# Key index and first gathers taken into the projection's last tiles, an earlier split of x, and expert ranking placed behind products

**Profiler page.** One profiled execution on the slowest core, in us unless ns is written; L12 is line 12 of the kernel. 1 busy time (PEld: TensorE's weight loads), 2 busy tenths in 40 slices (PEclk: granted clock), 3 DMA queues, 4 the chain that ended last, 5 costly groups with the idle time before them and its releaser, 6 DMA issues. The chain is left out here.

```text
span 2057.4 us, 27968 instructions
## 1 busy us (share of the span) xinstructions
PE 1822.9 (89%) x10085; PEld 1381.7 (67%) x10085; DVE 1376.4 (67%) x2456; ACT 945.6 (46%) x1783; POOL 796.2 (39%) x669
## 2 busy tenths in 40 slices
PE   6778786499999999997999279999999999999997
PEld 3466564255555555552676279999999999898986
DVE  7378784466655656561699497677776777677764
ACT  4222221155555555554344312565565555455553
POOL 0244444666666666632000012333443333333432
PEclk9899898599999999998999689999999999999999
DMA  9344445533333343321786632688888788888884
GB/s 331 116 164 144 164 143 162 123 85 87 90 83 88 85 94 84 87 61 61 260 292 225 214 85 56 197 266 258 267 256 251 234 274 247 235 253 234 251 235 81
DMA packets 172273, 356.08 MB, mean 173 GB/s; under 512 B 22788, under 2 KB 76038, under 8 KB 160456
## 3 DMA queue, kind: packets, MB, share of 16 engines
q1 hardware_dynamic: 145000, 287.94, 43.9%
q0 software_dynamic: 25600, 57.70, 13.8%
q10 hardware_dynamic: 1536, 8.66, 1.0%
HBM read 248.23 MB, written 103.69 MB: 171 GB/s over the span
## 5 line engine op out<-in xcount | busy, mean ns | idle before, releaser
L749 DVE TENSOR_REDUCE c_mx<-c_unit 128x2 f32<-128x832 f32 x256 | 253.2, 1021 | 210.9 <-PE c_unit L916 210.3
L836 ACT ACTIVATE c_e<-c_ps 128x512 f32<-128x512 f32 x416 | 244.6, 602 | 241.3 <-PE c_ps L930 213.8
L1529 DVE TENSOR_TENSOR f_w_low<-f_raw,f_w_high 128x704 fp32r<-128x704 f32 x256 | 228.4, 938 | 48.5 <-ACT f_w_high L1660 48.5
L708 POOL TENSOR_TENSOR c_es<-c_e 128x512 f32<-128x512 f32 x128 | 163.8, 1299 | 168.9 <-ACT c_e L836 168.9
L701 POOL DMA_INDIRECT c_rows<-kv_scratch,c_rowidx x208 | 199.0, 957 | 60.1 <-issue 57.6
L1660 ACT CAST f_w_high<-f_raw 128x704 fp32r<-128x704 f32 x256 | 185.7, 783 | 47.4 <-PE f_up L1736 47.4
L1496 POOL DMA_INDIRECT out<-f_y,f_row_at x64 | 115.9, 1811 | 215.5 <-DMA out<-f_y,f_row_at 99.8
L1481 POOL TENSOR_TENSOR f_xs_low<-f_xraw,f_xs_high 128x512 fp32r<-128x512 f32 x32 | 47.0, 1468 | 350.6 <-ACT f_xs_high L1652 350.6
L930 PE MATMUL c_ps<-c_q,c_kt 104*128 104x512 f32 x384 | 170.8, 458 | 5.6 <-ACT c_e L836 3.2
L1736 PE MATMUL f_up<-f_sup_high,f_xs_high 128*128 128x352 f32 x512 | 131.8, 339 | 41.8 <-DVE f_sup_low L1519 29.0
L1680 ACT ACTIVATE f_silu<-f_up 128x352 f32<-128x352 f32 x128 | 59.5, 464 | 232.4 <-PE f_up L1736 232.4
(11 more groups left out here) (224 smaller groups left out, 4409.0 us busy)
## 6 DMA issues: line engine op xcount, KB each, us to landing
f_raw<-w SPq DMA_DIRECT2D x64, 1408.0 KB, 6.7
f_raw<-w SPq DMA_DIRECT2D x64, 512.0 KB, 7.1
kv_scratch<-b_kvrow SPq DMA_DIRECT2D x32, 512.0 KB, 3.2
c_q<-qh_scratch SPq DMA_DIRECT2D x64, 256.0 KB, 5.2
f_raw<-w SPq DMA_DIRECT2D x64, 192.0 KB, 7.6
a_x<-x SPq DMA_DIRECT2D x8, 1024.0 KB, 9.6
xnt_scratch<-a_xt ACTq DMA_DIRECT2D x8, 1024.0 KB, 6.9
b_x<-xnt_scratch SPq DMA_DIRECT2D x8, 1024.0 KB, 6.1
```

The lines of the kernel that those rows point to most:

```text
L708: nc.gpsimd.tensor_tensor(es[:, u, j], e[:, u, j], e[:, u, 4 + j], ALU.add).then_inc(added, 1)
L749: nc.vector.tensor_reduce(mx[:, h, 2 * m:2 * m + 2, j], unit_of("scores", g, h, p)[:, :, 0:SLOTS], AX_X, ALU.max).then_inc(s1_read, 1)
L836: nc.scalar.activation(e[:, tt % 2, n], ps[at % 2][:], ACT.Exp, scale=SCALE).then_inc(exp_done, 1)
L1529: nc.vector.tensor_tensor(w13[1][:, at], raw13[:, r % 2, k], w13[0][:, at].bitcast(F32), ALU.subtract).then_inc(w13_low, 1)
```

**Starting point.**

| what | us |
|---|---|
| median of 3 runs | 2059.8 |
| the profiled execution: its time | 2059.24 |
| its span | 2057.4 |
| TensorE, VectorE, ScalarE, GpSimd busy in the span | 1822.9, 1376.4, 945.6, 796.2 |
| projection: last key rows issued for the store | 350.56 |
| attention: first transfer issued, first transpose of keys | 355.35, 382.77 |
| feed-forward: first transfer issued, first matmul | 1150.31, 1175.39 |
| TensorE busy from 1230 to 1290, and from 1290 to 1350 | 60.00, 60.00 |
| TensorE busy from 1600 to 2057 | 431.53 of 457 |

**Reference program.**

```python
h = layernorm(x)
q, k, v = rope(h @ Wq + bq), rope(h @ Wk + bk), h @ Wv + bv
idx = top_k(sigmoid(h @ Wr + br).T, int(1024 * 0.4))          # 409 keys for each batch and head
probs = softmax(where(mask(idx), q @ k.T / sqrt(32), -inf))
x = x + (probs @ v) @ Wo + bo
g = layernorm(x)
gates, experts = top_k(softmax(g @ gate_w.T), 6)
routed = sum(gates * (silu(g @ w1.T) * (g @ w3.T)) @ w2.T)    # of the 6 experts of a token
shared = (silu(g @ sw1.T) * (g @ sw3.T)) @ sw2.T
x = x + routed + shared
```

**Modification.** In the projection, the four chunks of the next x are split in a block's first three tiles and not one in each tile. The halves of the key ranking are merged in tile 26 and not in tile 30; the row numbers are computed there, transposed by TensorE into a bank of their own, and cast to the row index in tile 27. GpSimd issues the 13 gathers of the first group from tile 28 on, three in a tile, into tiles that outlive the stage. The keys no longer pass through DRAM, and the zeroing of the key tile and its constant rows move to the start of the projection; the attention stage loads only the identity and q before its keys. In the feed-forward stage, the expert values and the token table are loaded behind the shared weights, the table is awaited behind the low parts of these weights, each ranking round follows the products of its step, two rounds no longer precede the first step, and 20 instead of 17 shared steps come before the first expert.

```diff
+class KeysAhead:
...
+        self.rowidx = ctx.enter_context(nc.sbuf_tensor("ahead_rowidx", [P, groups, self.PIECES], U32))
+        self.rows = ctx.enter_context(nc.sbuf_tensor("ahead_rows", [P, 2, self.PIECES, P], F32))
+        self.kt = ctx.enter_context(nc.sbuf_tensor("ahead_kt", [P, 2, 4, self.KTW], F32R))
...
+    def gather(self, nc, t, g, n):
+
+        nc.gpsimd.indirect_dma_start(self.rows[:, g % 2, n], None, t["kv"][0:(g * 4 // HEADS + 1) * S * KV_HEADS], bass.IndirectOffsetOnAxis(self.rowidx[:, g, n:n + 1], 0)).then_inc(self.gathered[g % 2], 16)
...
+    MERGE = TILES - 6
+    SPLIT_AT = ((0, 1), (2,), (3,), ())
...
+            sp.dma_start(pick_rows[KeysAhead.MAXROW:P], t["pick_rows"]).then_inc(base_in, 16)
+            sp.dma_start(base[:], t["kv_base"]).then_inc(base_in, 16)
...
-                if n == TILES - 4:
+                if n == MERGE - 1:
...
             store(TILES - 1)
-            sp.wait_ge(kept, 2)
-            sp.dma_start(t["keys"], keys[:]).then_inc(keys_stored, 16)
...
+            dve.wait_ge(base_in, 32)
+            dve.wait_ge(kt_zeroed, 1)
+            for s in range(2):
+                nc.vector.tensor_copy(ahead.kt[KeysAhead.MAXROW:P, s], pick_rows[KeysAhead.MAXROW:P]).then_inc(kt_picked, 1)
...
-                upto = min(ROUNDS, -(-ROUNDS * (n + 1) // (TILES - 6)))
+                upto = min(ROUNDS, -(-ROUNDS * (n + 1) // (MERGE - 1)))
...
-                if n == TILES - 2:
+                if n == MERGE:
...
-                    nc.vector.tensor_tensor(keys[:, 0:TOPK], early_key[:], late_key[:], ALU.add).then_inc(kept, 1)
+                    nc.vector.tensor_tensor(early_key[:], early_key[:], late_key[:], ALU.add).then_inc(merged, 1)
+                    dve.wait_ge(merged, 6)
+                    nc.vector.tensor_scalar(keyf[:, 0:TOPK], early_key[:], float(KV_HEADS), base[:, 0:1], ALU.mult, ALU.add).then_inc(kept, 1)
                     dve.wait_ge(kept, 1)
-                    nc.vector.tensor_copy(keys[:, TOPK:], keys[:, TOPK - 1:TOPK].broadcast_to([ROWS, LISTED - TOPK])).then_inc(kept, 1)
+                    nc.vector.tensor_copy(keyf[:, TOPK:], keyf[:, TOPK - 1:TOPK].broadcast_to([ROWS, LISTED - TOPK])).then_inc(kept, 1)
+                if n == MERGE + 1:
+
+                    dve.wait_ge(key_turned, 1)
+                    for c in range(ahead.FULL):
+                        nc.vector.tensor_copy(ahead.rowidx[:, :, c:4 * ahead.FULL:ahead.FULL], pk[:, c * ROWS:(c + 1) * ROWS].rearrange("p (g j) -> p g j", j=4)).then_inc(ahead.indexed, 1)
+                    for j in range(4):
+                        nc.vector.tensor_copy(ahead.rowidx[j * DH:(j + 1) * DH, :, ahead.PIECES - 1],
+                                              pk[0:DH, ahead.FULL * ROWS:(ahead.FULL + 1) * ROWS].rearrange("p (g j) -> p g j", j=4)[:, :, j]).then_inc(ahead.indexed, 1)
...
-                    split(a + 1, jj)
+                    for k in SPLIT_AT[jj]:
+                        split(a + 1, k)
...
+            nc.gpsimd.memset(ahead.kt[:].bitcast(F32), 0.0).then_inc(kt_zeroed, 1)
             for n in range(TILES):
                 a, jj = divmod(n, PER)
                 if a + 1 < HALVES:
                     if jj == 0 and a >= 1:
 
                         pool.wait_ge(kv_projected, PER * a)
-                    low_x(a + 1, jj)
+                    for k in SPLIT_AT[jj]:
+                        low_x(a + 1, k)
                 if n:
                     low_k(n - 1)
                 rotate(n)
+                if n == MERGE + 2:
+
+                    pool.wait_ge(ahead.indexed, ahead.FULL + 4)
+                    for u in range(2):
+                        pool.wait_ge(kv_stored[u], 16 * (S // P // 2))
+                if n >= MERGE + 2:
+                    for piece in range(3 * (n - MERGE - 2), 3 * (n - MERGE - 1)):
+                        ahead.gather(nc, t, 0, piece)
             low_k(TILES - 1)
+            for piece in range(3 * (TILES - MERGE - 2), ahead.PIECES):
+                ahead.gather(nc, t, 0, piece)
...
+                if n == MERGE:
+
+                    pe.wait_ge(kept, 2)
+                    for c in range(ahead.FULL):
+                        nc.tensor.transpose(pk[:, c * ROWS:(c + 1) * ROWS], keyf[:, c * P:(c + 1) * P], ident[0:ROWS, 0:ROWS])
+                    nc.tensor.transpose(pk[0:DH, ahead.FULL * ROWS:(ahead.FULL + 1) * ROWS], keyf[:, ahead.FULL * P:], ident[0:ROWS, 0:ROWS]).then_inc(key_turned, 1)
...
-            sp.dma_start(keyu[:], t["keys"]).then_inc(key_in, 16)
-            sp.dma_start(base[:], t["kv_base"]).then_inc(key_in, 16)
             sp.dma_start(ident[:], t["ident"]).then_inc(consts, 16)
-            sp.dma_start(pick_rows[MAXROW:P], t["pick_rows"]).then_inc(consts, 16)
...
-            nc.gpsimd.memset(kt[:].bitcast(F32), 0.0).then_inc(set_up, 1)
...
-            pool.wait_ge(indexed, FULL + 4)
...
-            for g in range(2):
-                gather(g, 0, PIECES)
+            gather(1, 0, PIECES)
...
-            dve.wait_ge(key_in, 32)
-            nc.vector.tensor_copy(keyf[:], keyu[:]).then_inc(keyf_step, 1)
-            dve.wait_ge(keyf_step, 1)
-
-            nc.vector.tensor_scalar(keyf[:], keyf[:], float(KV_HEADS), base[:, 0:1], ALU.mult, ALU.add).then_inc(keyf_step, 1)
-            dve.wait_ge(key_turned, 1)
-            for c in range(FULL):
-                nc.vector.tensor_copy(rowidx[:, :, c:4 * FULL:FULL], pout[:, c * ROWS:(c + 1) * ROWS].rearrange("p (g j) -> p g j", j=4)).then_inc(indexed, 1)
-            for j in range(4):
-                nc.vector.tensor_copy(rowidx[j * DH:(j + 1) * DH, :, PIECES - 1],
-                                      pout[0:DH, FULL * ROWS:(FULL + 1) * ROWS].rearrange("p (g j) -> p g j", j=4)[:, :, j]).then_inc(indexed, 1)
-
             def move_v(g):
                 s = g % 2
...
-            pe.wait_ge(consts, 32)
-            pe.wait_ge(keyf_step, 2)
-            for c in range(FULL):
-                nc.tensor.transpose(pout[:, c * ROWS:(c + 1) * ROWS], keyf[:, c * P:(c + 1) * P], ident[0:ROWS, 0:ROWS])
-            nc.tensor.transpose(pout[0:DH, FULL * ROWS:(FULL + 1) * ROWS], keyf[:, FULL * P:], ident[0:ROWS, 0:ROWS]).then_inc(key_turned, 1)
-            pe.wait_ge(indexed, FULL + 4)
-            pe.wait_ge(keyf_step, 4)
...
-    BEFORE = 17
+    BEFORE = 20
...
+            sp.dma_start(ident[:], t["ident"]).then_inc(consts, 16)
+            load2(0, t["sw2"][0])
+            load2(1, t["sw2"][1])
             for half in range(2):
                 sp.dma_start(order[half * EXPERTS:(half + 1) * EXPERTS],
                              t["order"][:, 2 * half:2 * half + 2].rearrange("e b u s -> e (b u s)")).then_inc(order_in, 16)
-            load2(0, t["sw2"][0])
-            sp.dma_start(ident[:], t["ident"]).then_inc(consts, 16)
-            load2(1, t["sw2"][1])
...
-                if 0 <= i < ROUNDS - 2:
-                    rank(i + 2)
                 if here:
                     multiply(i)
                 if 1 <= i <= STEPS:
                     low_ht(i - 1)
-                if i == ROUNDS - 3:
+                if i < ROUNDS:
+                    rank(i)
+                if i == ROUNDS - 1:
                     list_tokens()
                     find_rows()
...
-            dve.wait_ge(consts, 48)
-            nc.vector.tensor_copy(token_at[:], token_row[:]).then_inc(padded, 2)
...
-            for n in range(2):
-                rank(n)
+            dve.wait_ge(consts, 48)
+            nc.vector.tensor_copy(token_at[:], token_row[:]).then_inc(padded, 2)
...
-            pe.wait_ge(consts, 48)
...
+                if i == ROUNDS:
+                    pe.wait_ge(listed, 2)
+                    nc.tensor.transpose(px[:, 0:P], lists[:], ident[:]).then_inc(list_turned, 1)
                 if i >= 2:
                     fall(i - 2)
-                if i == ROUNDS - 3:
-                    pe.wait_ge(listed, 2)
-                    nc.tensor.transpose(px[:, 0:P], lists[:], ident[:]).then_inc(list_turned, 1)
```

More of the change, by code:

```diff
@@ L93, in split_bias, with __init__ @@
             vector.tensor_copy(part[:, 1], rest[:, 1]).then_inc(self.step, 1)
+class KeysAhead:
+    FULL = TOPK // P
+    PIECES = 4 * FULL + 1
+    MAXROW = 3 * DH
+    KTW = 640
+    def __init__(self, nc, ctx):
+        groups = B * HEADS // 4
+        self.rowidx = ctx.enter_context(nc.sbuf_tensor("ahead_rowidx", [P, groups, self.PIECES], U32))
+        self.rows = ctx.enter_context(nc.sbuf_tensor("ahead_rows", [P, 2, self.PIECES, P], F32))
+        self.kt = ctx.enter_context(nc.sbuf_tensor("ahead_kt", [P, 2, 4, self.KTW], F32R))
+        self.indexed = ctx.enter_context(nc.semaphore("ahead_indexed"))
+        self.gathered = [ctx.enter_context(nc.semaphore(f"ahead_gathered{s}")) for s in range(2)]
+    def gather(self, nc, t, g, n):
```

(52 more changed lines are left out.)

**After the run.** The kernel now needs 2.9% less time.

The changed kernel takes 1997.92 us (median of 4 runs, 1994.53 to 2001.45), where the kernel before took 2058.34 us beside it. The ratio is 0.971, with a 95% interval of 0.9654 to 0.9767: about 60 us faster. The kernel before was run again beside the experiments, with medians of 2059.97 and 2054.65 us, so a difference between medians of two sets is known to some 5 us; where the ratios to the kernel before give another size, it is given too.

The account below looks back on a forecast made before the run. It took TensorE as nearest its limit in the projection, VectorE next once x is split earlier, and TensorE as full from 1230 on. Sum: 2059.8 - 18 - 21 - 23 = 1998 us, range 1978 to 2022.

Parts of the forecast that it names:

- Attention start: Start of the attention stage: with index and gathers made before, first key transpose at about 359; -24, less 3, net -21 us.
- The gathers between GpSimd's rotations: End of the projection: three gathers ahead of the last low key part delay the last store by about 3 us.
- Feed-forward start: Start of the feed-forward stage: first products some 14 us earlier, first transpose of h about 24 us earlier; net -23 us.
- The loss from alternating ranks and products: In the feed-forward stage, one us is lost while ranking rounds and products alternate.
- Projection: Projection stage: 26 us won at block starts, about 8 us lost to the merge in tile 26; net -18 us.
- The first: Seven block starts: x split earlier ends TensorE's 31.7 us of waits; VectorE then becomes the limit, so 26 us count.
- The second step: Tile 26: TensorE must wait for the merge on VectorE before it transposes the keys, costing about 8 us.
- Expert phase: Experts: denser scatters and weight loads might become the limit, 3 us lost in each of 32 pairs, 96 us; slower: 0.02.

**Why the prediction was right in its total, and where its terms were off.**

The kernel became 60 us faster mainly because two stages now start with a much shorter wait of TensorE. The attention stage transposes its first keys 10.4 us after the projection's last transpose, where it took 34.3 us before; the feed-forward stage transposes its first h 36.1 us after the router's last product, where it took 60.3 us. These 23.9 and 24.2 us are 48 of the 63.7 us between the two profiled executions. With the gathers put back into the attention stage the kernel took 2014.3 us, and with the old feed-forward stage 2031.5 us, against 1997.9 us. The forecast was 1998 us, from three terms: projection 18, attention start 21, feed-forward start 23.

- **Attention start, forecast 21 us: right, with 23.9 us.** The gathers were most of it (19.8 us of TensorE's wait came back when they were put back). The gathers between GpSimd's rotations were to delay the last store of key rows by 3 us, and delayed it by 2.8 us. Of these, 1.3 us fall before the last transpose of q and so into the projection's 4.4 us below; counted as the forecast did, the attention start gave 22.6 us and the projection 5.7.
- **Feed-forward start, forecast 23 us: right, with 24.2 us.** TensorE's wait for the first low weights, 29.0 us, stood behind a table that VectorE awaited for 21.3 us and did not need for them; in the kernel after it awaits the table for 2.4 us. Its next wait of 11.9 us stood behind ranking rounds, three and not two as the prediction said, since the first step had one more ahead of its product. In the trace after, the first product starts at 1131.9, 11.6 us after the stage's first load, where it was 25.1 us before. The loss from alternating ranks and products did not show: TensorE was busy for 86.69 of 88 us from 1142 to 1230. The loads, the table and the ranking rounds were only put back together, with the rest of the stage, so which of them gave how much is not shown.
- **Projection, forecast 18 us: wrong in size, 4.4 us.** Two steps of this term failed. The first took TensorE's waits of 31.7 us for the low part of x at seven block starts, and counted 26 of them as won once x is split earlier, with VectorE as the next limit. It was not: VectorE stayed at 33.49 of 40 us, and undoing the early split alone cost 16.3 us by the medians, 17.7 us in the projection's trace. The limit was a loop, to which the prediction gave no price, in which ScalarE's copy of v waits for the store of the key rows two tiles before, 149.3 us in 24 waits between 100 and 300; one turn took 7.66 us, in the kernel before too. With a third buffer for these rows the kernel took 1968.8 us, 29.1 us less, and only then was VectorE full in the same stretch, with 39.13 of 40 us. The same loop had made most of the wait at the block starts: with the third buffer, undoing the early split cost 5.1 us. The second step put the cost of the rest of the change at 8 us, TensorE's wait for the merge of the key ranking. The wait was 8.2 us as forecast, but the cost was 13.2 us in all: with the early split alone undone, this stage took 281.1 us, against 267.9 in the kernel before. The tile of the merge was 9.4 us longer there, with a wait of 9.6 us in it; behind the wait, in the changed kernel, TensorE ran at a granted clock of 0.65 for five microseconds and VectorE idled through them. Another 4.0 us stand at the two tiles in which VectorE does three ranking rounds and not two, as 52 rounds fall on 25 instead of 26 tiles; the prediction named the 25 tiles only as a reason to count 26 of the 31.7 us.
- **Expert phase, forecast without gain: wrong, 9.5 us won.** The prediction saw only a risk in placing the experts more densely, up to 96 us, and nothing of it came. The three shared steps that left them took waits away from TensorE, which stood at the low part of x for 12.8 us behind the first transpose of h before and for 7.6 us after: with 20 instead of 17 steps as the only change to the kernel before, the stretch from the first transpose of h to the end fell from 860.8 to 855.1 us, and the time came to 0.9963 of the kernel before. That covers 5.7 us by single traces, where five traces with the new stage spread over 5.3 us; the rest was not isolated.
- **The total, 1998 us forecast and 1997.9 us measured**, is so close by luck: the projection's missing 13.6 us met 9.5 us from the expert phase, which the forecast did not have, and 4 us more from the two starts than forecast.

**What to carry to other kernels.**

A wait on the busiest engine that repeats once in a block may be the visible end of a loop that turns in every tile: before moving the work that ends the wait, follow it on through the other engines until it reaches a buffer that comes free. A store's whole latency belongs to that loop when the tile has two buffers, and here one more buffer was worth 29 us where the reordering was worth 16, and 5 once the buffer was there. Rounds of work that are spread over tiles should divide evenly where such a loop sets the pace: here two odd rounds cost 4 us. At the start of a stage, look at what each engine's first instructions await in their order; a small table loaded last can hold up work that never reads it.

**What was not expected of the hardware.**

The store of the key rows, 512 KB from 128 partitions, landed after 3.2 us in the median before (3.1 to 3.9) and after 3.4 us in the kernel after (2.7 to 4.6). I had priced it as nothing, since the DMA engines were busy for less than half of the projection.

The Trainium skill, "DMA: Bandwidth & Descriptors", section "Anatomy of one DMA — SWDGE (gpsimd) path", gives a DMA on GpSimd's path a fixed cost of about 2 us besides the movement. These stores are issued by SyncE, so they do not test that figure. The gathers go by GpSimd's path, but none of them ran alone: with the gathers put back into the attention stage, 5.2 us passed from the issue of the last of 13 to the transpose that waited for them, beside the loads of q and the next gathers.
